# Scores by keys for four pairs of heads at a time, in four banks shared with queries and transposes

### Which function is being tuned?

```python
# x (4,1024,256), ctx (4,64,256), mask (4,1024,64); 16 heads of 16
qh, kh, vh = heads(layernorm(x) @ Wq.T + bq), heads(ctx @ Wk.T + bk), heads(ctx @ Wv.T + bv)
scores = einsum('bhqd,bhkd->bhqk', qh, kh) / sqrt(16)
scores = where(mask[:, None] == 0, -1e9, scores)
ctx2   = einsum('bhqk,bhkd->bhqd', softmax(scores), vh)
x = x + tanh(g_xattn) * (ctx2.transpose(0, 2, 1, 3).reshape(...) @ Wo.T + bo)
# then: top-1 of 8 experts by sigmoid(layernorm(x) @ Wr + br), gelu(h @ W1[e]) @ W2[e],
# times the winning probability and tanh(g_ffn), added to x
```

### What was edited?

The banks X and T form a list KS of four. A group of scores by keys is now four pairs of heads, one in each bank, so there are two groups a block and not four. X is now written by scores, transposes, queries and logits, and the waits that keep them apart are added. The order of the work in a step changes on TensorE and ScalarE.

```diff
-        X, SC, TS, O = ([bank[f"{n}{i}"] for i in range(2)] for n in "XSTO")
+        X, SC, O = ([bank[f"{n}{i}"] for i in range(2)] for n in "XSO")
+        KS = [bank[n] for n in ("T0", "T1", "X0", "X1")]
...
                 def exps(b, g):
...
-                    for j in (2 * g, 2 * g + 1):
+                    for j in range(4 * g, 4 * g + 4):
...
-                        act.activation(p_f[j % NPB][:], TS[j % 2][:], ACT.Exp).then_inc(s["exp_done"], 1)
+                        act.activation(p_f[j % NPB][:], KS[j % 4][:], ACT.Exp).then_inc(s["exp_done"], 1)
...
                         place_values(b.m)
                     if d is not None:
                         route_exp(d)
-                    if b is not None:
-                        exps(b, 1)
                     if a is not None:
                         q_hi(a)
                     if a is not None and a.k == 0:
                         gates()
                     if b is not None:
                         sums(b, 0)
-                        exps(b, 2)
+                        sums(b, 1)
                     if n is not None:
                         norm1(n)
                     if b is not None:
-                        sums(b, 1)
-                        exps(b, 3)
+                        exps(b, 1)
                     if c is not None:
                         x1_copy(c)
...
                     wait(pe, s["q_ready"], HC * a.k)
+                    wait(pe, s["exp_done"], NPAIR * (a.k - 1))
...
                     pe.wait_ge(s["xnT_ready"], HC * (a.k + 1))
+                    wait(pe, s["exp_done"], NPAIR * (a.k - 1) + 4)
                     for oc in range(HC):
...
                         pe.wait_ge(s["q_ready"], HC * (b.k + 1))
-                    for j in (2 * g, 2 * g + 1):
-                        wait(pe, s["exp_done"], NPAIR * b.k + j - 1)
-                        pe.matmul(TS[j % 2][:], sel[:, j, :], mx[b.h][:], start=True, stop=False)
+                        pe.wait_ge(s["xnT_ready"], HC * min(b.k + 2, NBLK))
+                        wait(pe, s["x1T_ready"], HC * (b.k - 1))
+                        wait(pe, s["zT_ready"], b.k - 1)
+                    else:
+                        pe.wait_ge(s["q_ready"], HC * min(b.k + 2, NBLK))
+                    for j in range(4 * g, 4 * g + 4):
+                        wait(pe, s["exp_done"], NPAIR * b.k + j - 3)
+                        pe.matmul(KS[j % 4][:], sel[:, j, :], mx[b.h][:], start=True, stop=False)
                     for n, (kk, qq) in enumerate(((kp_h, q_h), (kp_l, q_h), (kp_h, q_l))):
-                        for j in (2 * g, 2 * g + 1):
-                            r, c = slice(32 * (j % 4), 32 * (j % 4) + 32), j // 4
-                            mm = pe.matmul(TS[j % 2][:], kk[r, c, :], qq[b.h][r, c, :], start=False, stop=(n == 2))
+                        for j in range(4 * g, 4 * g + 4):
+                            r = slice(32 * (j % 4), 32 * (j % 4) + 32)
+                            mm = pe.matmul(KS[j % 4][:], kk[r, g, :], qq[b.h][r, g, :], start=False, stop=(n == 2))
...
                     if g == 1:
                         wait(pe, s["chain_slot"], 4 * (b.k - 2) + 2)
+                        wait(pe, s["den_ready"], 8 * b.k)
...
                     pe.wait_ge(s["q_ready"], HC * min(c.k + 3, NBLK))
+                    pe.wait_ge(s["exp_done"], NPAIR * min(c.k + 2, NBLK))
...
                         values(c, 3)
-                    if b is not None:
-                        key_scores(b, 1)
                     if a is not None:
                         queries(a)
...
                         ranks(d)
                     if b is not None:
-                        key_scores(b, 2)
+                        values(b, 1)
                     if c is not None:
                         project(c)
...
                     if b is not None:
-                        values(b, 1)
+                        key_scores(b, 1)
                     if a is not None:
                         token_scores(a, 0)
-                    if b is not None:
-                        key_scores(b, 3)
-                    if a is not None:
                         token_scores(a, 1)
                     if b is not None:
                         values(b, 2)
```

### Where does the old version spend its time?

The page is one execution under the profiler, slowest core; times in us unless marked ns, Lnnn a source line. Parts: engine busy times, 40 slices in busy tenths (PEclk is TensorE's granted clock), DMA queues, the critical chain, the costliest instruction groups (busy, mean ns, idle before and its releaser), DMA issues.

```text
span 539.0 us, 9206 instructions
## 1 busy us (share of the span) xinstructions
PE 481.3 (89%) x3314; PEld 369.0 (68%) x3314; DVE 394.1 (73%) x704; ACT 328.7 (61%) x503; POOL 182.0 (34%) x193
## 2 busy tenths in 40 slices
PE   4899999999999998882089999999999999999993
PEld 3444544454545443441089999999999999999993
DVE  4755788887879696686477787877877778677761
ACT  3438757575756644241176776777768877687760
POOL 6580242627263625035202223222131232212311
PEclk9979999999999998586569999999999999999998
DMA  6563030121220202020497676777667775776400
GB/s 177 144 196 103 1 99 0 51 89 50 88 90 0 80 1 78 2 77 35 152 330 239 236 245 200 229 258 251 205 213 263 230 252 176 232 269 227 129 21 19
DMA packets 56332, 77.28 MB, mean 143 GB/s; under 512 B 9162, under 2 KB 47179, under 8 KB 56288
## 3 DMA queue, kind: packets, MB, share of 16 engines
q1 hardware_dynamic: 52272, 65.51, 37.8%
q0 software_dynamic: 4016, 11.20, 5.9%
HBM read 65.50 MB, written 11.77 MB: 143 GB/s over the span
## 4 chain that ended last, share of the span: by engine, by line
PE 43%; DMA 2%; DVE 2%; ACT 1%; issue 1%; SPq 1%; POOL 0%; POOLq 0%
PE O L1414 19%; PE S L1401 15%; PE T L1401 8%; DMA g<-bins 2%; PE X L1387 1%; DVE h_l L1339 1%; ACT h_h L1299 1%; ACT h_f L1295 1%; DVE w_l L1321 0%; POOL out L1264 0%; DVE xe L1334 0%; SPq L283 0%; SPq L282 0%; SPq L1238 0%; DVE o L1353 0%
## 5 line engine op out<-in xcount | busy, mean ns | idle before, releaser
L1264 POOL DMA_INDIRECT out<-o,o_idx x39 | 63.5, 1628 | 209.7 <-DVE o L1353 167.7
L1414 PE MATMUL O<-w_h,h_h 128*128 128x256 f32 x312 | 91.7, 294 | 1.1 <-DVE h_l L1339 0.6
L1414 PE MATMUL O<-w_h,h_l 128*128 128x256 f32 x312 | 88.2, 283 | 0.0
L1414 PE MATMUL O<-w_l,h_h 128*128 128x256 f32 x312 | 88.2, 283 | 0.0
L1401 PE MATMUL S<-xeT_h,w_h 128*128 128x256 f32 (+1 forms) x240 | 67.9, 283 | 2.1 <-DVE xeT_l L1344 2.1
L1401 PE MATMUL S<-xeT_l,w_h 128*128 128x256 f32 (+1 forms) x240 | 68.1, 284 | 0.0
L1401 PE MATMUL S<-xeT_h,w_l 128*128 128x256 f32 (+1 forms) x240 | 68.1, 284 | 0.0
L1339 DVE TENSOR_TENSOR h_l<-h_f,h_h 128x512 fp32r<-128x512 f32 x78 | 51.9, 688 | 21.4 <-ACT h_h L1299 21.4
L1326 DVE TENSOR_TENSOR w_l<-w_raw,w_h 128x2048 fp32r<-128x2048 f32 x23 | 52.6, 2289 | 14.3 <-ACT w_h L1286 14.3
L1414 PEld LDWEIGHTS O<-w_h,h_h 128*128 128x128 f32 x312 | 59.4, 190 | 3.5 <-DVE h_l L1339 2.8
L1414 PEld LDWEIGHTS O<-w_l,h_h 128*128 128x128 f32 x312 | 59.5, 191 | 0.0
(11 more groups left out here) (184 smaller groups left out, 1106.4 us busy)
## 6 DMA issues: line engine op xcount, KB each, us to landing
w_raw<-W SPq DMA_DIRECT2D x46, 1024.0 KB, 6.7
g<-bins SPq DMA_DIRECT2D x16, 260.0 KB, 3.0
xt<-x SPq DMA_DIRECT2D x8, 512.0 KB, 4.8
pay<-x SPq DMA_DIRECT2D x8, 512.0 KB, 3.5
bins<-padding POOLq DMA_DIRECT2D x2, 1170.0 KB, 8.7
mi<-mask SPq DMA_DIRECT2D x8, 128.0 KB, 4.6
miT<-maskT SPq DMA_DIRECT2D x8, 128.0 KB, 2.9
g<-bins SPq DMA_DIRECT2D x7, 130.0 KB, 2.1
```

The lines of the kernel that those rows point to most:

```text
L1264: pool.indirect_dma_start(out=out_rows, out_offset=bass.IndirectOffsetOnAxis(ap=o_idx[b.h][:, t:t + 1], axis=0), in_=o_sb[b.h][:, t, :], i ...
L1414: mm = pe.matmul(O[t][:, 0:H], hh[b.h][:, f, z], ww[b.h][:, f, :], start=(f == 0 and n == 0), stop=(f == FC - 1 and n == 2))
```

### What were the times without the change?

| | us |
|---|---|
| median of 3 runs | 541.45 (538.91 to 542.96) |
| the profiled execution, its own time | 540.78 |
| its span | 539.0, mean granted clock 0.942 |
| TensorE busy | 481.3 (89%) |
| VectorE busy | 394.1 (73%) |
| ScalarE busy | 328.7 (61%) |
| GpSimd busy | 182.0 (34%) |

### What was predicted before the run?

TensorE's own order of work was taken to bound the attention stage; 3.0 to 3.4 us of waits less 1.6 us saved gave +1.4 to +1.8 us a block, about +9 us over six blocks: 550 us, range 541 to 557 us.

### Did it help?

Slower: a run takes 8.2% more time than it did.

The changed kernel takes 585.85 us (median of 4 runs, 583.46 to 587.22), against 541.82 us (4 runs) for the kernel before: ratio 1.0817, 95% interval 1.0758 to 1.0876. It is 44 us slower. The forecast was 550 us, 541 to 557 us: the direction was right, the size far off.

What follows compares the result with a forecast made beforehand.

Steps and rivals of the forecast that it cites:

- TensorE's order sets the pace: Attention stage: TensorE is busy for over nine tenths, a block takes about 25.8 us, any new wait counts in full.
- scores for four pairs at a time save 1.6 us of products a block: Scores by keys: products by sel and 32-row rounds take 4.6 us a block in place of 6.2 us.
- four waits on TensorE: Attention stage: waits of scores, queries, projection and token scores add 3.0 to 3.4 us a block together.
- The wait of the scores for the copy of the transposed x: Scores now write X, so they wait for ScalarE's later copy, ending at 131.40 us: 0.6 us added.
- The queries' wait for four exponentials: Queries write banks of pairs 2 and 3: 2.2 us or more of exponentials, 1.3 us of fill, 0.9 us added.
- The projection's wait for its context: Projection's second half: routing and reciprocal come some 2 us later, projection moves about 1 us: 0.6 to 1 us added.
- The wait for the maxima between two groups of token scores: Token scores side by side: each group's maxima take VectorE 1.29 us for 0.83 us of products: 0.9 us added.
- +1.4 to +1.8 us for a block: Attention stage: waits of 3.0 to 3.4 us against 1.6 us saved, about +9 us over six full blocks.
- The other outcome that the forecast weighed: Attention stage: only 1 us of waits a block against 1.6 us saved, about 537 us; faster by over 1%: chance 0.12.

### Why the direction was right and the size wrong

The main cause of the 44 us, worth nearly half of them, is the place of the second group of values. The change put it right behind the ranks, without the scores and the projection between. It writes the bank in which the ranks lie, and VectorE reads them out only after a reciprocal (3.32 us) and a product (1.35 us). TensorE stood still there for up to 4.5 us a block, 23.8 us in six blocks, and its clock then fell to the lower of its two levels, 1.2 GHz and not 2.4 (granted clock 0.50, values 1.06 us each and not 0.59 us, projection 5.51 us and not 3.72 us). With the projection put ahead again and all else kept, the kernel took 564.3 us in place of 585.9 us; with this move alone in the old kernel, banks and groups untouched, it took 563.5 us (one run) against 540.1 us. The move back takes away 20 to 21.5 us and the move alone adds 23.4 us. The rest, 24 us with the projection ahead, lies in waits that stand at the shared banks and behind groups of four, and in some lower clock; no run tells what the banks and the groups cost each by itself. So the direction would have been right without the overlooked wait too (564.3 us, 4.65% slower), but that time also lies above the forecast of 541 to 557 us: the waits that were listed were put too low as well.

Point by point:

- That TensorE's order sets the pace and any new wait on it counts in full: right. It was idle for 0.71 us of a block of 25.8 us before and for 7.96 us of 34.0 us after.
- That scores for four pairs at a time save 1.6 us of products a block: right in kind and put too low. The two groups take 2.12 and 2.00 us, 4.1 us together, where four groups took 6.3 us (1.56, 1.55, 1.53 and 1.65 us): 2.2 us saved. Three rounds of four products of 32 rows take 0.90 us, as rounds of two took 0.89 us. The Trainium skill, page TensorEngine Tiling (Array Packing), section Tiling Modes, says that tiles work independently of each other, four of them at 32 rows each; this trace agrees, with 0.90 us for four products side by side.
- The step that failed is the list of what is added. It gave four waits on TensorE, 3.0 to 3.4 us a block together, and passed over a fifth: the second values' wait for the ranks to be read out, 4.47 us in the block looked at. The wait stands in the code of before, where it cost nothing, since scores and projection (over 5 us) lay between; the diff takes them away. The forecast looked at waits that the diff adds, and at the projection's context, but not at old waits whose cover it removes.
- Its second part is the clock. The forecast took every duration at the full clock. With four products by the query weights put into the wait, so that only 0.96 us of it was idle, the projection took 3.72 us again and the kernel 574.6 us: some 10 to 11 of the 44 us are lower clock, not waiting. The Trainium skill, page TensorE: Matmul & The Clock Gate, section What's actually happening, calls the throttled state the default one, which activity releases. The traces agree: behind the pause of 4.47 us the granted clock was 0.50, and with the pause filled it was 1.00.
- The wait of the scores for the copy of the transposed x was put at 0.6 us. TensorE now pauses there for 1.25 us, and paused for 0.23 us before: 1.0 us added.
- The queries' wait for four exponentials was put at 0.9 us and measured 1.32 us. But another wait stands right behind it: with the exponentials of the queries' banks done first, that pause went and the first values paused for 1.33 us, for the one-hot that now comes behind four exponentials on ScalarE. From the scores to the first values it took 8.33 us either way. That kernel's time was 557.6 us (553.2 to 563.5) against 564.3 us, a gain that its trace, of an execution of 563.45 us, doesn't explain.
- The projection's wait for its context was put at 0.6 to 1 us. It is hidden as long as the 4.47 us wait lies ahead of it; with the projection put ahead again it was 1.82 us in a block.
- The wait for the maxima between two groups of token scores was put at 0.9 us and took 0.41 us.
- With the projection ahead a block took 30.57 us, 4.75 us above before, at full clock, and the next two 31.20 and 32.07 us, at granted clocks of 0.94 and 0.90. The forecast said +1.4 to +1.8 us for a block. The idle time in the block of 30.57 us is 1.82 (context), 1.32 (queries), 1.24 (scores), 0.65 (first values), 0.58 (exponentials for the third values), 0.48 and 0.42 (maxima) us, 6.5 us in all, 5.8 us more than before; the first values and the third values had not been listed, and only the maxima came out below the forecast. TensorE's busy time fell by 1.06 us (24.05 against 25.11 us), not by the 2.2 us of the groups, and 5.8 less 1.06 us are the 4.75 us. The rest of the saving went where groups of products now stand beside or around a pause, which is left out of these figures: the third values took 1.42 us in place of 1.00 us, the two groups of token scores 2.42 us in place of 1.95 us and the projection 3.89 us in place of 3.65 us, each up to the start of the next work.
- The other outcome that the forecast weighed, about 537 us with waits that hide behind one another: no kernel with groups of four came below 553 us.

Letting VectorE read the ranks, with the slots and the low parts of the queries, before its reciprocal didn't help: 588.9 us. The values' wait fell to 1.08 us, and the projection waited 4.04 us for its context. What helped was work on TensorE between the ranks and the values (564.3 us). Moving only the two readings of the bank ahead of the reciprocal was not tried. Whether four at a time can win at all with another order of all three engines wasn't tried.

### What carries over to other kernels?

Where a diff reorders a full engine's list, go through every old wait of each item that moves and ask what covered it: list the releaser's own place in its engine's list and the work that stood between. A wait on the pacing engine is to be priced at its length and at the clock of what follows, here 4.47 us and 2.65 us more. A saving made by a longer group is paid for by each engine whose next small task, here the routing's exponential, now stands behind the longer group.

### What did the runs show of the hardware that I had not expected?

- The granted clock fell after short pauses too: with the second values moved alone, a pause of 1.85 us was followed by values of 0.90 and 1.06 us and a projection of 4.64 us. With the projection put ahead in the changed kernel, a pause of 1.82 us ahead of its second half was followed by 1.99 us for eight products, full clock. In that same trace the values at 113.9 us, behind a pause of 1.24 us and the scores, took 0.62 us, and those at 144.3 us, behind one of 1.33 us and the scores, 1.06 us. The length of the last pause alone doesn't tell.
- A product of 128x512 in f32 takes two instructions of about 0.45 us: eight of them 7.11 us.
- A product of 128x32 on VectorE (rsel) took 2.17 us in place of 0.18 us where it met a sum of two 128x1024 operands on GpSimd. The 128x512 product ctxn took 1.35 us in place of 0.69 us in the changed kernel where such a sum ran, from 126.65 to 128.99 us. GpSimd's timeline of the kernel in which VectorE reads the ranks first, where rsel started at 128.80 us:

```profile
128.56 2.36 POOL L422 TENSOR_TENSOR pay<-pay,bo_b 128x1024 f32<-128x1024 f32 x1
```

It ends at 130.92 us and rsel at 130.97 us, as if it had waited for its end. The addition to base, which reads one input from a PSUM bank (O), started at 128.73 us under the same sum and took 0.15 us, as elsewhere. The Trainium skill, page GPSIMD Engine Reference, section Specifications, says that GpSimd shares its SBUF interfaces with VectorE and contends with VectorE's instructions that have two inputs in SBUF. The trace agrees for rsel, 2.17 us in place of 0.18 us, whose two inputs both lie in SBUF.
